# Routed results written instead of added by DMA, and a last stage shared by GpSimd, VectorE and ScalarE

**Profile.** One profiled execution on the slowest core, in us unless ns is written; L12 is line 12 of the kernel. 1 busy time (PEld: TensorE's weight loads), 2 busy tenths in 40 slices (PEclk: granted clock), 3 DMA queues, 4 the chain that ended last, 5 costly groups with the idle time before them and its releaser, 6 DMA issues. The chain is left out here.

```text
span 904.4 us, 17768 instructions
## 1 busy us (share of the span) xinstructions
PE 781.0 (86%) x5402; PEld 462.4 (51%) x5402; DVE 565.9 (63%) x1271; ACT 470.7 (52%) x962; POOL 407.2 (45%) x495
## 2 busy tenths in 40 slices
PE   4639999999899997899999999997998399999910
PEld 4413444444344443345454544543777399999910
DVE  3269877777877795677787797567350044444438
ACT  0300766656766664567756666664543255555500
POOL 2200243221252354234434463214777378888853
PEclk9955799989999999699999999989999699999965
DMA  5161422443213443111453400042223235455446
GB/s 107 41 172 48 135 65 74 141 121 100 82 55 91 142 134 94 44 55 55 127 143 107 121 26 3 2 117 109 71 75 95 65 48 72 65 70 67 62 102 177
DMA packets 104531, 78.63 MB, mean 87 GB/s; under 512 B 11849, under 2 KB 99666, under 8 KB 102018
## 3 DMA queue, kind: packets, MB, share of 16 engines
q1 hardware_dynamic: 84546, 65.92, 26.0%
q0 software_dynamic: 13280, 8.48, 6.8%
q10 hardware_dynamic: 6624, 3.21, 1.4%
HBM read 36.88 MB, written 41.12 MB: 86 GB/s over the span
## 5 line engine op out<-in xcount | busy, mean ns | idle before, releaser
L1490 DVE TENSOR_REDUCE rowmax<-bank 128x1 f32<-128x512 f32 (+3 forms) x608 | 362.3, 656 | 113.0 <-PE bank L1171 76.6
L1029 ACT ACTIVATE probs<-bank 128x512 f32<-128x512 f32 (+1 forms) x608 | 300.9, 594 | 113.3 <-PE bank L1258 111.3
L1167 PE MATMUL bank<-QK 72*128 72x512 bf16 (+3 forms) x768 | 222.5, 350 | 18.6 <-DMA QK<-qk_parts 18.6
L1258 PE MATMUL bank<-QK 75*128 75x512 bf16 (+3 forms) x768 | 211.2, 338 | 21.0 <-ACT probs L1029 10.9
L1274 PE MATMUL bank<-probs,vg 128*32 128x512 f32 (+3 forms) x1536 | 150.8, 509 | 1.1 <-POOL probs L889 1.1
L889 POOL TENSOR_SCALAR_AFFINE_SELECT probs<-probs 128x512 f32<-128x512 f32 x128 | 81.0, 642 | 153.2 <-ACT probs L1029 143.0
L952 POOL DMA_INDIRECT routed_results<-QK x78 | 121.6, 1559 | 40.0 <-issue 40.0
L1167 PEld LDWEIGHTS bank<-QK 72*128 72x128 bf16 x768 | 68.8, 101 | 133.6 <-DVE rowmax L1490 59.3
L1258 PEld LDWEIGHTS bank<-QK 75*128 75x128 bf16 x768 | 72.4, 101 | 101.5 <-ACT probs L1029 62.4
L1171 PE MATMUL bank<-maskb,identb 128*128 128x128 bf16 (+2 forms) x352 | 91.2, 259 | 0.0
L852 POOL TENSOR_SCALAR gparts<-gmax 128x32 bf16<-128x32 f32 x16 | 4.7, 293 | 189.0 <-DVE gmax L1497 189.0
(11 more groups left out here) (188 smaller groups left out, 765.0 us busy)
## 6 DMA issues: line engine op xcount, KB each, us to landing
routed_rows<-empty_row SPq DMA_DIRECT2D x48, 390.0 KB, 4.3
QK<-qk_parts SPq DMA_DIRECT2D x96, 192.0 KB
qk_parts<-parts SPq DMA_DIRECT2D x16, 384.0 KB, 2.7
QK<-routed_rows SPq DMA_DIRECT2D x39, 130.0 KB, 2.3
routed_results<-empty_row SPq DMA_DIRECT2D x4, 512.0 KB, 6.3
v_all<-in_down_w SPq DMA_DIRECT2D x8, 256.0 KB, 4.9
probs<-in_up_w SPq DMA_DIRECT2D x1, 2048.0 KB, 7.8
routed_results<-y_all ACTq DMA_DIRECT2D x8, 256.0 KB, 2.5
```

Of the source, the lines that this page charges most:

```text
L1029: act.activation(pr4[:, u % PR, h:h + pack(w), 0:w], exp_bank[XBANK[nx][0]][:, 0:w * pack(w)].rearrange("p (h t) -> p h t", h=pack(w)), AC ...
L1167: m = mm(bank[:, w * n:w * n + w], QS4[0:KA, q % NG, h0 + n, P * i:P * i + P], KS4[0:KA, q % NG, h0 + n, c0:c0 + w], start=n == 0 or not d ...
L1258: m = mm(exp_bank[bank][:, w * n:w * n + w], KS4[0:KB, q, h + n, P * j:P * j + P], QS4[0:KB, q, h + n, t0:t0 + w], start=True, stop=True)
L1490: dve.tensor_reduce(rowmax[:, q % 2, h0:h0 + nh, i, c0 // CH], row_bank[RBANK[NR * (q % NG) + f][0]][:, 0:w * nh].rearrange("p (h s) -> p ...
```

**Timings so far.**

| | before |
|---|---|
| median of the runs | 903.99 us |
| the profiled execution: its time, its span | 906.19 us, 904.4 us |
| busy: TensorE, VectorE, ScalarE, GpSimd | 781.0, 565.9, 470.7, 407.2 us |
| mean granted TensorE clock | 0.92 |
| 78 scatters of results on GpSimd (L952) | 725.57 to 871.40 us, 1.55 us each |
| loads of the results issued from (L754) | 872.68 us |
| last stage, first addition to last instruction of VectorE | 876.43 to 901.68 us |

**Task.**

```python
h = _layernorm(x) * (1 + cb) + sb
scores = sigmoid(xf @ gate_w + bias)
top_scores, top_idx = top_k(scores, 2)            # two of 8 experts per token
...
combined = einsum('teh,te->th', eo * 0.1, w)      # eo: the experts' outputs, w: normed scores
shared = (gelu(xf @ sw_up + sb_up) @ sw_down + sb_down) * 0.1
out = shared + combined
out = out / (max(abs(out), axis=-1) + 1e-06)
x = x + gb * out
```

**Patch.** The shared expert's result stays in SBUF (`acc`). The indirect DMAs of results write their rows instead of adding them, so rank 0 isn't stored ahead and rank 1 isn't zeroed. Both ranks are loaded to `routed`. In the last stage GpSimd adds rank 0 to `acc` and multiplies by the gate; VectorE adds rank 1, reduces, inverts, scales two of the four 128-wide tiles of a chunk and adds `x`; ScalarE scales the other two. The factor 0.1 is dropped, with 1e-5 in place of 1e-6.

```diff
-        second = qk[:, 4096:4096 + NT * D].rearrange("p (n d) -> p n d", n=NT)
+        routed = qk[:, 4096:4096 + 2 * NT * D].rearrange("p (r n d) -> p r n d", r=2, n=NT)
...
-                    if last and s[0] == "exp" and s[1:] in ZERO_AT:
-                        zero_second(ZERO_AT.index(s[1:]))
...
             for c in range(NC):
-                sp.dma_start(acc[:, 4 * c:4 * c + 4, :], res[:, 0, 4 * c:4 * c + 4, :]).then_inc(results_loaded[c], 16)
-                sp.dma_start(second[:, 4 * c:4 * c + 4, :], res[:, 1, 4 * c:4 * c + 4, :]).then_inc(results_loaded[c], 16)
+                for r in range(2):
+                    sp.dma_start(routed[:, r, 4 * c:4 * c + 4, :], res[:, r, 4 * c:4 * c + 4, :])\
+                      .then_inc(results_loaded[c], 16)
...
+            pool.memset(tiny[:, :], 1e-5)
...
-                    pool.wait_ge(prefilled, 16 * (PREFILLS + len(ZERO_AT)))
+                    pool.wait_ge(prefilled, 16 * PREFILLS)
...
-                        slot_out[:, k, t, :], None, bounds_check=2 * B * T - 1, oob_is_err=False, compute_op=ALU.add)\
+                        slot_out[:, k, t, :], None, bounds_check=2 * B * T - 1, oob_is_err=False)\
                         .then_inc(results_sent[k], 16)
 
-            pool.wait_ge(acc_stored, 16 * NC)
             slot_tiles(pool, send)
 
-            pool.wait_ge(gate_scaled, 1)
-            for m in range(NC):
-                pool.wait_ge(summed, m + 1)
-                pool.tensor_tensor(fin[:, m, :, :], acc[:, 4 * m:4 * m + 4, :],
-                                   gate_tenth[:, m // 2:m // 2 + 1, :].broadcast_to([P, 4, D]), ALU.mult)\
-                    .then_inc(gated, 1)
+            for m in range(NC + 1):
+                if m < NC:
+                    pool.wait_ge(results_loaded[m], 32)
+                    a = acc[:, 4 * m:4 * m + 4, :]
+                    pool.tensor_tensor(a, a, routed[:, 0, 4 * m:4 * m + 4, :], ALU.add).then_inc(rank0_added, 1)
+                if m >= 1:
+                    n = m - 1
+                    pool.wait_ge(summed, n + 1)
+                    pool.tensor_tensor(fin[:, n, :, :], acc[:, 4 * n:4 * n + 4, :],
+                                       gates[:, 1, n // 2:n // 2 + 1, :].broadcast_to([P, 4, D]), ALU.mult)\
+                        .then_inc(gated, 1)
...
-                act.wait_ge(shared_copied, c + 1)
-                act.dma_start(res[:, 0, 4 * c:4 * c + 4, :], acc[:, 4 * c:4 * c + 4, :]).then_inc(acc_stored, 16)
...
             slot_tiles(act, step)
+
+            for m in range(NC):
+                act.wait_ge(inverted, m + 1)
+                act.wait_ge(gated, m + 1)
+                for t in range(2, 4):
+                    ins = act.activation(fin[:, m, t, :], fin[:, m, t, :], ACT.Copy, scale=amax_inv[:, m % 2, t:t + 1])
+                ins.then_inc(scaled, 1)
...
-            dve.tensor_scalar(gate_tenth[:, :, :], gates[:, 1, :, :], 0.1, None, ALU.mult).then_inc(gate_scaled, 1)
...
             for m in range(NC + 1):
                 if m < NC:
                     cc = m % 2
-                    dve.wait_ge(results_loaded[m], 32)
+                    dve.wait_ge(rank0_added, m + 1)
                     sums = acc[:, 4 * m:4 * m + 4, :]
-                    dve.tensor_tensor(sums, sums, second[:, 4 * m:4 * m + 4, :], ALU.add).then_inc(summed, 1)
+                    dve.tensor_tensor(sums, sums, routed[:, 1, 4 * m:4 * m + 4, :], ALU.add).then_inc(summed, 1)
                     dve.wait_ge(summed, m + 1)
-                    dve.tensor_reduce(amax[:, cc, :], acc[:, 4 * m:4 * m + 4, :], AX.X, ALU.max,
-                                      apply_absolute_value=True).then_inc(fin_step, 1)
+                    dve.tensor_reduce(amax[:, cc, :], sums, AX.X, ALU.max, apply_absolute_value=True)\
+                        .then_inc(fin_step, 1)
                     dve.wait_ge(fin_step, 2 * m + 1)
-                    dve.tensor_scalar(amax[:, cc, :], amax[:, cc, :], 0.1, 1e-6, ALU.mult, ALU.add).then_inc(fin_step, 1)
+                    dve.tensor_tensor(amax[:, cc, :], amax[:, cc, :], tiny[:, :], ALU.add).then_inc(fin_step, 1)
+                    dve.wait_ge(fin_step, 2 * m + 2)
+                    if m >= 2:
+                        dve.wait_ge(scaled, m - 1)
+                    dve.reciprocal(amax_inv[:, cc, :], amax[:, cc, :]).then_inc(inverted, 1)
                 if m >= 1:
-                    cc = (m - 1) % 2
+                    n, cc = m - 1, (m - 1) % 2
                     dve.wait_ge(gated, m)
-                    dve.wait_ge(inverted, m)
-                    for t in range(4):
-                        n = 4 * (m - 1) + t
-                        ins = dve.scalar_tensor_tensor(out=fin[:, m - 1, t, :], in0=fin[:, m - 1, t, :],
-                                                       scalar=amax_inv[:, cc, t:t + 1], in1=x_sb[:, n, :],
-                                                       op0=ALU.mult, op1=ALU.add)
-                    ins.then_inc(fin_done, 1)
-                if m < NC:
-                    dve.wait_ge(fin_step, 2 * m + 2)
-                    dve.reciprocal(amax_inv[:, m % 2, :], amax[:, m % 2, :]).then_inc(inverted, 1)
+                    dve.tensor_tensor(fin[:, n, 0:2, :], fin[:, n, 0:2, :],
+                                      amax_inv[:, cc, 0:2].unsqueeze(2).broadcast_to([P, 2, D]), ALU.mult)\
+                        .then_inc(scaled_here, 1)
+                    dve.wait_ge(scaled_here, m)
+                    dve.wait_ge(scaled, m)
+                    dve.tensor_tensor(fin[:, n, :, :], fin[:, n, :, :], x_sb[:, 4 * n:4 * n + 4, :], ALU.add)\
+                        .then_inc(fin_done, 1)
```

More of the change, by code:

```diff
@@ L97 @@
 assert PREFILLS * PREFILL_ROWS * P >= E * REGION + (E - 1) * SLOTS
-ZERO_ROWS = 8
-ZERO_AT = [(0, u, 0) for u in (2, 5, 8, 10)]
 EARLY = (B - 1) * TT
@@ L389, in adaln_block @@
         amax = sb("amax", [P, 2, 4])
+        tiny = sb("tiny", [P, 4])
         scale_row = sb("scale_row", [P, B, D])
@@ L455, in adaln_block @@
         amax_inv = rs2
-        gate_tenth = obg
         dw = v_all[:, :, :].rearrange("p (e c) h -> p e c h", e=E)
@@ L544, in adaln_block @@
         wt_copied = sem("wt_copied")
-        acc_stored = sem("acc_stored")
         prefilled = sem("prefilled")
@@ L574, in adaln_block @@
         inverted = sem("inverted")
-        gate_scaled = sem("gate_scaled")
         summed = sem("summed")
+        rank0_added = sem("rank0_added")
+        scaled = sem("scaled")
+        scaled_here = sem("scaled_here")
         gated = sem("gated")
@@ L669, in prefill @@
                   .then_inc(prefilled, 16)
[L671 to L675, removed]
             def store_shift(b, q, t):
@@ L1046, in _ @@
             batches(act, body)
-            res = result_dram.rearrange("(r n p) d -> p r n d", r=2, p=P)
             def gelus_of(c):
@@ L1758, in _ @@
             dve.wait_ge(bias_loaded, 16 * 6)
-            dve.wait_ge(y_fetched, 4 * B - 2)
-            dve.tensor_scalar(gate_tenth[:, :, :], gates[:, 1, :, :], 0.1, None, ALU.mult).then_inc(gate_scaled, 1)
             dve.wait_ge(ffn_loaded, 16 * (1 + E))
```

**Effect.** The kernel now needs 0.59% more time.

Over 20 runs of each kernel the median went from 907.13 to 911.63 us. The ratio is 1.0059, 95% interval 1.0037 to 1.0082: the changed kernel is slower by some 3 to 7 us. Its profiled execution took 916.81 us with a span of 914.2 us.

What follows compares the result with a forecast made beforehand. It took TensorE to set the routed stage and GpSimd and VectorE, excluding each other, to set the last stage's chunks. The sum was 904 - 4 (scatters) + 7 (chunks) + 1 (first addition) = 908 us, range 898 to 915.

Steps and rivals of the forecast that it cites:

- The two engines exclude each other: Last stage: GpSimd and VectorE tensor-tensors block each other, 4.2 us a chunk before overlap; if not, 2.75 us, about 899 us.
- A chunk of about 3.9 us: Last stage: 4.2 us less some overlapped start and end, up from 3.07; eight chunks cost some 7 us more.
- the first addition: Start of the last stage: GpSimd's first addition of rank 0 puts 1.3 us ahead of the eight chunks.
- The scatter's length comes from the adding: Scatters of routed results: a writing one takes 0.96 us, an adding one 1.55; staying at 1.55 was in the slower case.
- Some 4 us off the end of the routed stage: Routed stage's end: without GpSimd's 7.1 us backlog only two scatters follow the last result, about 3 us.
- The end: After the last VectorE instruction: the forecast sum has no term for any change there.

**Why the prediction was right, and which sizes were off.**

The prediction was 908 us from 904, a gain at the scatters outweighed by a longer last stage. Measured were 911.63 from 907.13, a ratio of 1.0059 (1.0037 to 1.0082). The main cause is that in the last stage GpSimd and VectorE run tensor-tensors on SBUF one after the other and not side by side: a chunk went from 3.07 to 4.17 us, and the stage from 25.25 to 33.87 us. The writing scatters gave back 3.2 us of this, and 1.6 us were lost at the end.

That the measured step of 4.5 us lies so close to the forecast one of 4 is in part luck. In the traces the pieces add up to 7.06 us (-3.2, +8.6 and +1.6, where the forecast had -4, +8.3 and nothing), the upper part of what the interval allows, and each of the three came out costlier than forecast, so the sum was some 3 us too low.

- *The two engines exclude each other.* It was read off one VectorE operation near the start that took 1.46 us under one of GpSimd's. It holds where VectorE's operation reads two operands in SBUF: in the changed kernel a scaling of 256 columns takes 1.36 us, ending 0.29 us after GpSimd's addition, and 0.42 us where GpSimd is idle. It does not hold for all of VectorE's work: the reduction, with one input, takes 0.69 us beside GpSimd's product, and as long where GpSimd is idle, in the first chunk of the changed kernel with its adding scatters put back. With the same division of work but one operand of VectorE's in PSUM, the scaling takes 0.40 us beside a running GpSimd product, a chunk takes 2.92 us and the stage 26.14. With GpSimd's addition left out, the scaling takes 0.40 us and a chunk 3.21 us. So it is GpSimd's new addition, put in one file with VectorE's work, that costs the time, and not the hand-overs between the engines, which the PSUM kernel keeps.

 The Trainium skill, page "SBUF — State Buffer", section "Who interferes with whom", says that "A DVE instruction with two SBUF inputs contends with a GpSimd instruction that reads SBUF" (DVE is VectorE), that one with at most one SBUF input, outside VectorE's 2-port modes, does not, and that "Issue order, not op shape, decides who blocks." By these rules the PSUM operands should free VectorE; the traces agree, 1.36 us against 0.40. They agree on the order too: in the kernel with PSUM operands VectorE's addition, still with both operands in SBUF, started 0.07 us first, and GpSimd's took 1.74 us instead of 1.26.

- *A chunk of about 3.9 us.* This was the full sum of 4.2 us less some overlap of starts and ends. There was next to no overlap: 4.17, so this term was too small. The stage was forecast 8.3 us longer (7 for the chunks, 1.3 for the first addition) and is 8.6 us longer. That this came out so close is luck: eight chunks longer by 1.10 us and the first addition would make 10.1, but from VectorE's first addition of rank 1 to its last there are only seven steps, and the last of them, with no GpSimd addition beside it, took 3.22 us.

- *The scatter's length comes from the adding.* Held: 0.98 us for the writing scatter, which keeps its bounds check, against 1.55.

- *Some 4 us off the end of the routed stage, with two scatters behind the last result.* This step was mis-sized. The last two tiles come 1.8 us apart, so three scatters follow the last weighted rows, and the time from these rows to the end of the last scatter is 3.89 us, where it was 7.07 and about 3 was forecast; the gain is 3.2 us.

- *The end.* That the time from the last VectorE instruction to the end of the span would stay was taken for granted: the sum has no term for it. It grew from 2.72 to 4.35 us. The last store landed 2.3 us after its issue in both kernels. What came later is the end of GpSimd's closing drain, which starts together with GpSimd's last product: it took 5.72 us before and 7.77 us in the changed kernel, where it ended 1.6 us after SyncE was done with the stores. In the four kernels measured with writing scatters (the changed one, the one with PSUM operands, the one without GpSimd's addition, and the kernel before with only its scatters changed) the drain took 7.77 us and the time at the end was 4.2 to 4.6 us; in the two with adding scatters (before, and the changed kernel with its adding scatters put back) 5.72 us and 2.7 to 2.8 us. So the drain's length goes with the kind of the scatters; why stays open.

The longer last stage alone, with the adding scatters put back, made the kernel 1.0109 times as long as before (1.0054 to 1.0165). The writing scatters alone gave 1.0023 (0.9988 to 1.0058), so their gain could not be seen in whole runs; the trace leaves 1.7 us of it, 3.2 at the scatters less 1.5 at the end.

**What to carry to other kernels.**

Before work is moved from VectorE to GpSimd to balance them, add up the tensor-tensor operations of both that read two operands in SBUF: that sum, and not the longer engine, was the bound of a chunk here. VectorE's three (0.69 + 0.40 + 0.69) and GpSimd's two (1.26 each) make 4.3 us, and a chunk took 4.17, while all of VectorE's work unhindered makes 0.69 + 0.69 + 0.17 + 0.18 + 0.40 + 0.69 = 2.8. An operand in PSUM took VectorE's operations out of that sum here (a chunk of 2.92 us); making the small tensor-scalar on the largest values a tensor-tensor in SBUF did not. And a busy VectorE in a profile may be one that waits: compare a record with the same shape elsewhere in the trace. Last, look at what closes the program: a change elsewhere can move the end from the last store to another engine, as here by 1.6 us.

**What the runs showed of the hardware that was not expected.**

An addition of 4 numbers per partition costs 0.60 us when it starts under GpSimd's product, and 0.17 with one of its operands in PSUM (the other, `tiny`, still in SBUF). With both in SBUF it takes 0.16 us where GpSimd is idle, in the first chunk of the changed kernel with its adding scatters put back, so it is the waiting and not the place of the operands that costs the time. In the kernel before, the tensor-scalar form of that step, which reads one tensor only, took 0.61 to 0.68 us in the same place, so giving it up for a tensor-tensor bought nothing. The lone addition:

```profile
882.16 0.16 DVE L1808 TENSOR_TENSOR amax<-amax,tiny 128x4 f32<-128x4 f32 x1
```

The tensor-scalar of before:

```profile
886.26 0.61 DVE L1796 TENSOR_SCALAR amax<-amax 128x4 f32<-128x4 f32 x1
```

Adding by DMA costs GpSimd itself: 1.55 us a scatter against 0.98. The software queue moved the same 8.5 MB in 13,280 packets before and in 4,544 after (packets, MB, share of 16 engines; before, then after):

```profile
q0 software_dynamic: 13280, 8.48, 6.8%
```

```profile
q0 software_dynamic: 4544, 8.47, 2.9%
```

GpSimd's closing drain took 5.72 us in the kernels with adding scatters and 7.77 us in those with writing ones; with the scatters' kind as the only edit it went from the one to the other.
